# Two reorderings near the end of a fused convolution and MLP kernel: another PSUM bank for one matrix product, and a pair of post steps moved

## The chip, the cores and the metric

The kernel runs on one Trainium2 chip, as the same program on its 8 cores, each on 4 of the 32 images. No core talks to another. The metric is device microseconds of the slowest core, and less is better. Times inside an execution are microseconds from the start of the span of one core, the slowest, as the hardware profiler took it.

## The reference

The input x is (32, 56, 56, 128) in float32. Cut to what matters:

```python
x = x + conv(_ln_c(x))         # layer norm over the 128 channels, 1x1 conv to 64,
                               # 3x3 grouped conv (32 groups), 1x1 conv to 128,
                               # batch norm and relu after each, inner residual
t = x as tokens
t = t + ffn(_ln_t(t))          # _ln_t: layer norm over the channels again

def ffn(x):
    # argmax over four windows of 16 channels (> 0.5) -> nibbles
    # two positions per token, two small MLPs (40-40-40-40): add, sub
    y = where(m_add, mlp_add(x_ge), where(m_sub, mlp_sub(x_ge), x_ge))
    lo, hi = round(y[..0, 25]), round(y[..1, 25]); carry = round(y[..1, last]) > 0.5
    return x with 2 * one_hot(lo) added at 32:48, 2 * one_hot(hi) at 36:52, carry at 40
```

## The kernel before

Each core works through GROUPS = 14 groups (0 to 13) of 7 tiles of 128 tokens (896 tokens, 448 KB). A ring of 7 slots in SBUF holds x and the output. Every engine has one loop over `step`, in which an order written out by hand calls the stages, each for the group `step - n`. The engines are tied by semaphores alone. An engine runs its queue in order, so an instruction that waits holds everything behind it.

The stages of one group, in the order of its life:

- VectorE `stats1`, `moments(n)`; ScalarE `roots(n)` (a square root, L758); VectorE `inverse(n, 0..3)` (reciprocal at L1070, last step at L1082); GpSimd `scales` and `normalise`. One call of moments, roots and inverse serves two norms: the first of group n and the second of group n - 5.
- TensorE `transpose`, `conv1` (L416), `conv2` (L441, into bank `p2`, read by ScalarE's `h2_out`), `conv3` (L456, L465, into `p3`).
- VectorE `residual(g, 0)` (L1090, reads `p3` behind conv3) and `residual(g, 1)` (L1095), then `stats2` (L1034), and the second norm as above.
- VectorE `features(g, 0..6)` (L1116 to L1157) from the norm; for groups 1 to 11 GpSimd does the first part.
- TensorE `features(g)` (three transposes, L482), ScalarE `ft_out` (L723), TensorE `layer0(g, c)` for c = 0, 1, 2 (L505), ScalarE `h0_out(g, c)` (L732), TensorE `layer1(g, c)` (L518), ScalarE `h1_out(g, part)` (L744), TensorE `layer2(g)` (L550; for group 13 `layer2_last`, L532), ScalarE `yt_out` (L752), TensorE `outputs` (one transpose, L564).
- GpSimd `base_pool` (L893: the output's base, seven copies with scale and shift for a group), and VectorE `post(g, 0..7)`: 0 reads TensorE's outputs (`yclip`, L1163), 1 rounds (L1184), 2 and 3 pick (L1187, L1191), 4 builds the one-hot rows (L1194), 5 and 6 add them (L1202), 7 adds the carry (L1206). Groups 1 to 8 are posted in pairs: parts 1 to 7 of (7, 8) run once, under the name of group 8, over 14 tiles. SP's `store` (L337) waits for part 7.

The banks of layer 1. The product is made in three parts, c = 0, 1, 2. Part 0 of groups 0 to 12 lands in bank `p1`, columns 0 to 256; parts 1 and 2 in `pm`. Layer 2 writes its rows `pyt` into `p1` too (columns 0 to 128), and ScalarE copies them out in `yt_out`:

```python
bank, first, n = ((p1, 0, 2 * P), (pm, 2 * P, 2 * P), (pm, P, P))[c]
pyt = p1[0:NB * YROWS, 0:P]
if c == 0 and 1 <= g < GROUPS - 1:
    pe.wait_ge(yt_ready, g)
```

so `layer1(g, 0)` waits until `yt_out(g - 1)` has read `p1`. Bank `p2` belongs to conv2, whose last group, 13, is read by `h2_out(13)` in step 18 (h2_ready 14).

Steps 18 to 21 are the stretch in question. LAST_CONV is 19. In step 18 and before, TensorE runs layer2 of the previous group, layer0(g, 1), layer1(g, 0), outputs of the previous group, layer0(g, 2) for g = step - 8. Step 19 treats group 11, step 20 group 12, step 21 group 13. In step 20 ScalarE's queue begins with `roots(18)`, which serves group 13's second norm and waits for VectorE's `moments(18)`; `h0_out(12, 0)` stands behind it, then `h1_out(11, 1)`, `h0_out(12, 1)`, `yt_out(11)`, `h1_out(12, 0)`, `h0_out(12, 2)`. VectorE's queue in its step 20 begins with features(11, 3..6) and inverse(17), then residual(13, 0), post(9, 0), features(12, 0..6), residual(13, 1), stats2(13), moments(18), post(8, 4..6), and step 21 opens with inverse(18, 0), post(8, 7), inverse(18, 1..3) between posts of groups 9 and 10, and features(13, 0..6).

Of the kernel before, what the change touches and what calls it, by code (L numbers as in the profile page):

```python
# [24 lines left out]
P = 128  # L25
# [58 lines left out]


FIRST_FEATURES = 8


FILLED, FEATURED, DRAINS, LAST_ROWS, LAST_CONV = 6, 9, 14, 16, 19
# [31 lines left out]
def build(nc, x, early, late, out):  # L121
    ctx = ExitStack()
    with ctx:
# [167 lines left out]
        def layer1_rows(g, c):  # L291

            if g == GROUPS - 1:
                bank, first, n = ((p2, 2 * P, 2 * P), (pm, 2 * P, 2 * P), (ph0, 0, P))[c]
            else:
                bank, first, n = ((p1, 0, 2 * P), (pm, 2 * P, 2 * P), (pm, P, P))[c]
            return bank[0:UNITS * U1, first:first + n]

        with nc.Block() as block:
# [62 lines left out]
            def _(pe):  # L362
# [145 lines left out]

                def layer1(g, c):

                    if c == 0 and 1 <= g < GROUPS - 1:
                        pe.wait_ge(yt_ready, g)
                    if c == (2 if g == GROUPS - 1 else 1) and g >= 1:
                        pe.wait_ge(h1_ready, 2 * g)
                    pe.wait_ge(h0_ready, 3 * g + c + 1)
                    lo, n = cols(c)
                    for p in range(2):
                        last = nc.tensor.matmul(layer1_rows(g, c), l1_sb[:, p], h0_sb[:, c, n * p:n * p + n],  # L518
                                                start=(p == 0), stop=(p == 1))
                    last.then_inc(h1_psum, 1)  # L520
# [45 lines left out]
                for step in range(STEPS):  # L566
                    if step < FILLED:
                        at(step - 2, GROUPS, transpose)
                        at(step - 5, GROUPS, conv2, 0)
                        at(step - 5, GROUPS, conv2, 1)  # L570
                        at(step - 3, 1, spread_conv3)
                        at(step - 5, GROUPS, conv2, -1)
                        at(step - 2, KEEP_WARM, keep_warm)
                        at(step - 2, GROUPS, conv1)
                        at(step - 2, KEEP_WARM - 2, keep_warm)
                        at(step - 5, GROUPS, conv3)
                    elif step == FIRST_FEATURES:
                        at(step - 3, GROUPS, conv1)
                        at(step - 5, GROUPS, conv2, 0)
                        at(step - 5, GROUPS, conv2, 1)  # L580
                        at(step - 5, GROUPS, conv2, -1)
                        at(step - 8, GROUPS, features)
                        at(step - 2, GROUPS, transpose)
                        at(step - 5, GROUPS, conv3)
                        at(step - 8, GROUPS, layer0, 0)
                        at(step - 8, GROUPS, layer0, 1)
                        at(step - 8, GROUPS, layer1, 0)
                        at(step - 8, GROUPS, layer0, 2)
                        at(step - 8, GROUPS, layer1, 1)
                        at(step - 8, GROUPS, layer1, 2)  # L590
                    elif step < LAST_ROWS:
                        at(step - 8, GROUPS, features)
                        if step > FILLED:
                            at(step - 3, GROUPS, conv1)
                        at(step - 5, GROUPS, conv2, 0)
                        at(step - 5, GROUPS, conv2, 1)
                        at(step - 5, GROUPS, conv2, -1)
                        at(step - 9, GROUPS, layer2)
                        at(step - 2, GROUPS, transpose)
                        at(step - 2, KEEP_WARM, keep_warm)  # L600
                        at(step - 8, GROUPS, layer0, 0)
                        at(step - 5, GROUPS, conv3)
                        at(step - 8, GROUPS, layer0, 1)
                        at(step - 8, GROUPS, layer1, 0)
                        at(step - 9, GROUPS, outputs)
                        at(step - 8, GROUPS, layer0, 2)
                        if step < LAST_ROWS - 1:
                            at(step - 8, GROUPS, layer1, 1)
                            at(step - 8, GROUPS, layer1, 2)
                    elif step < LAST_CONV:  # L610
                        at(step - 8, GROUPS, features)
                        at(step - 3, GROUPS, conv1)
                        at(step - 5, GROUPS, conv2, 0)
                        at(step - 5, GROUPS, conv2, 1)
                        at(step - 5, GROUPS, conv2, -1)
                        at(step - 9, GROUPS, layer1, 1)
                        at(step - 9, GROUPS, layer1, 2)
                        at(step - 8, GROUPS, layer0, 0)
                        at(step - 5, GROUPS, conv3)
                        at(step - 9, GROUPS, layer2)  # L620
                        at(step - 8, GROUPS, layer0, 1)
                        at(step - 8, GROUPS, layer1, 0)
                        at(step - 9, GROUPS, outputs)
                        at(step - 8, GROUPS, layer0, 2)
                    elif step == LAST_CONV:
                        at(step - 8, GROUPS, features)
                        at(step - 9, GROUPS, layer1, 1)
                        at(step - 9, GROUPS, layer1, 2)
                        at(step - 8, GROUPS, layer0, 0)
                        at(step - 8, GROUPS, layer0, 1)  # L630
                        at(step - 9, GROUPS, layer2)
                        at(step - 8, GROUPS, layer1, 0)
                        at(step - 9, GROUPS, outputs)
                        at(step - 8, GROUPS, layer0, 2)
                        at(step - 7, GROUPS, features)
                        at(step - 8, GROUPS, layer1, 1)
                    elif step == LAST_CONV + 1:
                        at(step - 8, GROUPS, layer0, 0)
                        at(step - 8, GROUPS, layer0, 1)
                        at(step - 9, GROUPS, layer1, 2)  # L640
                        at(step - 9, GROUPS, layer2)
                        at(step - 8, GROUPS, layer1, 0)
                        at(step - 8, GROUPS, layer0, 2)
                        at(step - 9, GROUPS, outputs)
                        at(step - 8, GROUPS, layer1, 1)
                    elif step == LAST_CONV + 2:
                        at(step - 8, GROUPS, features)
                        at(step - 9, GROUPS, layer1, 2)
                        at(step - 8, GROUPS, layer0, 0)
                        at(step - 8, GROUPS, layer0, 1)  # L650
                        at(step - 8, GROUPS, layer0, 2)
                        at(step - 9, GROUPS, layer2)
                        at(step - 8, GROUPS, layer1, 0)
                        at(step - 9, GROUPS, outputs)
                        at(step - 8, GROUPS, layer1, 2)
                        at(step - 8, GROUPS, layer1, 1)
                    elif step == LAST_CONV + 3:
                        layer2_last(0)
                        layer2_last(1)
                        at(step - 9, GROUPS, outputs)  # L660

            @block.scalar
            def _(act):
# [70 lines left out]
                def h1_out(g, part):  # L734
# [2 lines left out]
                        bank, first, lo, n = ((p2, 2 * P, 0, 2 * P), (ph0, 0, 2 * P, P), (pm, 2 * P, 3 * P, 2 * P))[part]  # L737
                        act.wait_ge(h1_psum, 3 * g + part + 1)
                    else:
                        bank, first, lo, n = ((p1, 0, 0, 2 * P), (pm, P, 2 * P, 3 * P))[part]  # L740
                        act.wait_ge(h1_psum, 3 * g + (1, 3)[part])
                    if g >= 1:
                        act.wait_ge(yt_psum, g)
# [215 lines left out]
            def _(dve):  # L959
# [248 lines left out]
                for step in range(STEPS):  # L1208
# [108 lines left out]
                    elif step == LAST_CONV + 1:  # L1317
# [5 lines left out]
                        at(step - 3, GROUPS + BEHIND, inverse, 2)  # L1323
                        at(step - 9, GROUPS, features, 6)
                        at(step - 3, GROUPS + BEHIND, inverse, 3)
                        at(step - 7, GROUPS, residual, 0)
                        at(step - 11, GROUPS, post, 0)
                        at(step - 8, GROUPS, features, 0)
                        at(step - 8, GROUPS, features, 1)
# [8 lines left out]
                        at(step - 7, GROUPS, stats2, 2)  # L1338
                        at(step - 2, GROUPS + BEHIND, odd_stats)
                        at(step - 2, GROUPS + BEHIND, moments)  # L1340
                        at(step - 12, GROUPS, post, 4)
                        at(step - 12, GROUPS, post, 5)
                        at(step - 12, GROUPS, post, 6)
                    elif step == LAST_CONV + 2:
                        at(step - 3, GROUPS + BEHIND, inverse, 0)
                        at(step - 13, GROUPS, post, 7)
                        at(step - 3, GROUPS + BEHIND, inverse, 1)
                        at(step - 12, GROUPS, post, 1)
                        at(step - 3, GROUPS + BEHIND, inverse, 2)
# [181 lines left out]
```

## Time and profile before

| | us |
|---|---|
| median of 3 runs | 160.01 |
| lowest and highest | 159.82, 160.11 |
| the profiled execution | 160.56 |
| its span on the slowest core (core 6) | 158.7 |
| spans of the 8 cores | 157.0 to 158.7 |
| granted TensorE clock of the cores | 0.988 to 0.997 |

A profile gives for each engine the instructions with start and duration, and for the idle time before one the instruction that released it. PE is TensorE's matmul, PEld its weight load, which overlaps the matmul ahead; DVE is VectorE, ACT ScalarE, POOL GpSimd. Ends of matmuls are modelled and overlap the start of the next by some tenths, so the distance between two starts tells more than a duration.

### The profile page before, as it was taken

To read this page: it belongs to the slowest core of one execution; us is meant where nothing else is said; L and a number is where in the kernel's file an instruction comes from. 1 tells how busy PE (TensorE), PEld (TensorE's weight loads), DVE (VectorE), ACT (ScalarE), POOL (GpSimd) and SP (SyncE) were. 2 spreads that over 40 slices of the span, in tenths; PEclk is the share of its full clock that TensorE was granted. 3 is DMA by queue.
4 is the path that set the end of the run, shared out by engine and by line. 5 is a ranking of instruction groups with operands and counts; after the bars stand their busy time and mean duration, and the time that the engine had idled before them with its cause. 6 is when DMAs were issued, how large, how long until landed. Compare 5 with 4: busy or idle time off the path is not lost.

```text
span 158.7 us, 4016 instructions; the slowest of 8 cores (157.0 to 158.7 us)
## 1 busy us (share of the span) xinstructions
PE 144.3 (91%) x1281; PEld 89.2 (56%) x1281; DVE 133.2 (84%) x505; ACT 102.0 (64%) x214; POOL 116.0 (73%) x287
## 2 busy tenths in 40 slices
PE   7968979998689999999999999999999999987950
PEld 3424433455257584857667584857565656765720
DVE  0479787799999998998979998896989797799981
ACT  3038993658667788787878788787744444565720
POOL 8558742443824999898988999898969999985600
PEclk9999999999999999999999999999999999999995
DMA  4767636243270230626042710234021400004284
GB/s 134 142 191 228 166 123 179 61 116 77 103 174 4 49 120 5 167 116 165 14 81 100 269 26 0 63 156 134 4 52 57 178 0 4 0 4 202 89 345 175
DMA packets 6724, 16.95 MB, mean 107 GB/s; under 512 B 944, under 2 KB 2992, under 8 KB 6704
## 3 DMA queue, kind: packets, MB, share of 16 engines
q1 hardware_dynamic: 6560, 16.56, 34.9%
q8 instruction: 10, 0.16, 0.4%
q10 hardware_dynamic: 144, 0.15, 0.3%
q14 instruction: 10, 0.08, 0.2%
HBM read 7.13 MB, written 6.42 MB: 85 GB/s over the span
## 4 chain that ended last, share of the span: by engine, by line
PE 75%; DVE 6%; DMA 5%; ACT 5%; POOL 4%; issue 3%; SPq 1%; POOLq 0%; DVEq 0%; ACTq 0%
PE p L441 17%; PE pm L518 12%; PE p L465 9%; PE p L518 9%; PE p L416 7%; PE pt L397 6%; PE ph L505 5%; PE p L550 4%; DMA xo_sb<-x_dram 3%; POOL z_sb L907 3%; PE p L456 2%; DMA win<-win 2%; ACT zt_sb L675 1%; PE ph L482 1%; ACT win L689 1%
## 5 line engine op out<-in xcount | busy, mean ns | idle before, releaser
L893 POOL TENSOR_SCALAR xo_sb<-xo_sb,rs_sb 128x128 f32<-128x128 f32 x98 | 50.8, 531 | 0.2
L441 PE MATMUL p<-win,late_sb 128*32 128x448 f32 x336 | 34.3, 539 | 1.7 <-issue 1.3
L907 POOL TENSOR_SCALAR z_sb<-xo_sb,rs_sb 128x128 f32<-128x128 f32 x60 | 33.7, 572 | 2.7 <-POOL rs_sb L881 2.7
L877 POOL TENSOR_SCALAR rs_sb<-stats 128x14 f32<-128x14 f32 x19 | 5.0, 263 | 27.5 <-DVE rs_sb L1082 27.4
L732 ACT ACTIVATE h_sb<-ph 123x512 f32<-123x512 f32 (+1 forms) x38 | 19.8, 522 | 7.9 <-PE ph L505 7.6
L441 PEld LDWEIGHTS p<-win,late_sb 128*32 128x32 f32 x336 | 10.8, 109 | 20.9 <-issue 20.5
L689 ACT ACTIVATE win<-p,bn_bias,bn_scale 64x448 f32<-64x448 f32 x28 | 20.1, 719 | 2.9 <-PE p L416 2.4
L518 PE MATMUL pm<-h_sb,late_sb 123*126 123x256 f32 (+1 forms) x108 | 21.3, 336 | 0.0
L1026 DVE BATCH_NORM_STATS2 stats<-xo_sb 128x6 f32<-128x256 f32 x42 | 16.9, 417 | 5.2 <-DMA xo_sb<-x_dram 5.2
L712 ACT ACTIVATE z_sb<-xo_sb,rs_sb 128x128 f32<-128x128 f32 x38 | 17.2, 489 | 5.6 <-POOL rs_sb L881 5.3
L518 PEld LDWEIGHTS pm<-h_sb,late_sb 123*126 123x126 f32 x108 | 17.0, 188 | 3.6 <-issue 2.2
L1090 DVE TENSOR_TENSOR z_sb<-p,z_sb 128x896 f32<-128x896 f32 x14 | 15.2, 1084 | 3.8 <-PE p L465 3.7
L465 PE MATMUL p<-w_sb,h_sb 64*128 64x128 f32 (+1 forms) x224 | 17.4, 277 | 0.0
L699 ACT ACTIVATE h_sb<-p,bn_bias,bn_scale 128x448 f32<-128x448 f32 x14 | 10.1, 724 | 10.1 <-PE p L441 10.1
L1034 DVE BATCH_NORM_STATS2 stats<-xo_sb 128x6 f32<-128x256 f32 x42 | 16.1, 417 | 0.1
L1095 DVE SCALAR_TENSOR_TENSOR xo_sb<-z_sb,xo_sb 128x896 f32<-128x896 f32 x14 | 15.5, 1109 | 0.3
L518 PE MATMUL p<-h_sb,late_sb 123*126 123x256 f32 x56 | 15.0, 390 | 0.9 <-ACT yt_sb L752 0.9
L465 PEld LDWEIGHTS p<-w_sb,h_sb 64*128 64x128 f32 (+1 forms) x224 | 14.7, 174 | 1.7
L397 PE MATMUL pt<-early_sb,z_sb 128*128 128x128 f32 x98 | 13.7, 280 | 1.9 <-POOL z_sb L907 1.9
L416 PE MATMUL p<-zt_sb,early_sb 128*32 128x448 f32 x112 | 13.4, 551 | 1.7 <-ACT zt_sb L675 1.4
L505 PE MATMUL ph<-ft_sb,l_sb 96*123 96x256 bf16 (+1 forms) x76 | 13.8, 263 | 0.8 <-ACT h_sb L732 0.7
L397 PEld LDWEIGHTS pt<-early_sb,z_sb 128*128 128x128 f32 x98 | 10.5, 141 | 6.5 <-issue 4.3
(109 smaller groups left out, 250.8 us busy)
## 6 DMA issues: line engine op xcount, KB each, us to landing
out_dram<-xo_sb SPq DMA_DIRECT2D x14, 448.0 KB, 2.6
xo_sb<-x_dram SPq DMA_DIRECT2D x13, 448.0 KB, 4.1
win<-win SPq DMA_DIRECT2D x24, 114.0 KB, 2.3
late_sb<-late_dram SPq DMA_DIRECT2D x1, 544.0 KB, 5.6
win<-win SPq DMA_DIRECT2D x4, 85.5 KB, 2.2
xo_sb<-x_dram SPq DMA_DIRECT2D x1, 256.0 KB, 3.6
xo_sb<-x_dram SPq DMA_DIRECT2D x1, 192.0 KB, 5.3
early_sb<-early_dram ACTq DMA_DIRECT2D x1, 145.0 KB, 3.8
```

The source lines that it names most:

```text
L397: last = nc.tensor.transpose(pt[:, P * j:P * j + P], z_sb[:, v, j], ident)
L416: last = nc.tensor.matmul(p1[32 * b:32 * b + 32, 0:NH].rearrange("p (j a) -> p j a", j=NJ), w1_sb[:, HALF * h:HALF * h + HALF], zt_sb[:, v ...
L441: last = nc.tensor.matmul(p2[32 * b:32 * b + 32, 0:NH].rearrange("p (k a) -> p k a", k=NK), v2_sb[:, h, dx + 1, HALF * o:HALF * o + HALF], ...
L465: last = nc.tensor.matmul(p3[lo - P * j:hi - P * j, P * j:P * j + P], h2_sb[rows, lo - NH * o:hi - NH * o], w3_sb[rows], start=False, stop ...
L505: last = nc.tensor.matmul(layer0_bank(g, c)[0:UNITS * U0, n * p:n * p + n], l0_sb[:, c, p], ft_sb[:, g % 2, lo:lo + n], start=True, stop=True)
L518: last = nc.tensor.matmul(layer1_rows(g, c), l1_sb[:, p], h0_sb[:, c, n * p:n * p + n], start=(p == 0), stop=(p == 1))
L689: nc.scalar.activation(dst, p1[block, 0:NH].rearrange("p (a k) -> p k a", k=NK), ACT.Relu, scale=bn_scale[block, BN_SCALE1 + h:BN_SCALE1 + ...
L712: last = nc.scalar.activation(z_sb[:, v, j], x_sb[:, v, j], ACT.Identity, scale=rs_sb[:, v, 0, j:j + 1], bias=rs_sb[:, v, 1, j:j + 1])
L732: nc.scalar.activation(h0_sb[:, c, 0:n], layer0_bank(g, c)[0:UNITS * U0, 0:n], ACT.Relu).then_inc(h0_ready, 1)
L893: last = nc.gpsimd.tensor_scalar(o_sb[:, v, j], o_sb[:, v, j], rs_sb[:, w, 2, NJ + j:NJ + j + 1], rs_sb[:, w, 1, NJ + j:NJ + j + 1], ALU.m ...
L907: last = nc.gpsimd.tensor_scalar(z_sb[:, v, j], x_sb[:, v, j], rs_sb[:, v, 0, j:j + 1], rs_sb[:, v, 1, j:j + 1], ALU.mult, ALU.add)
L1026: nc.vector.bn_stats(stats[:, v, 2 * i:2 * i + 2].rearrange("p t s -> p (t s)"), x_sb[:, v, 2 * i:2 * i + 2].rearrange("p t c -> p c t"))
```

## The change

Two edits. First, from group 10 on (`H1_APART = 10`) part 0 of layer 1 goes to `p2`, columns 0 to 256, which conv2 no longer needs, and its waits change from `yt_ready` to `h2_ready` 14 and `h1_ready` 2(g - 1) + 1, that is `h1_out(g - 1, 0)`. `h1_out` reads from there. In step 20 `layer1(12, 0)` goes ahead of `layer2(11)`; ScalarE's order stays. Second, on VectorE the parts 4 to 7 of the pair (7, 8) move within and from steps 20 and 21: part 4 ahead of residual(13, 0), parts 5 to 7 behind it and ahead of post(9, 0). No instruction is added or removed but semaphore waits.

```diff
+H1_APART = 10
 
             if g == GROUPS - 1:
                 bank, first, n = ((p2, 2 * P, 2 * P), (pm, 2 * P, 2 * P), (ph0, 0, P))[c]
+            elif c == 0 and g >= H1_APART:
+                bank, first, n = p2, 0, 2 * P
             else:
                 bank, first, n = ((p1, 0, 2 * P), (pm, 2 * P, 2 * P), (pm, P, P))[c]
...
-                    if c == 0 and 1 <= g < GROUPS - 1:
+                    if c == 0 and 1 <= g < H1_APART:
                         pe.wait_ge(yt_ready, g)
+                    if c == 0 and g >= H1_APART:
+                        pe.wait_ge(h2_ready, GROUPS)
+                        pe.wait_ge(h1_ready, 2 * (g - 1) + 1)
...
                         at(step - 9, GROUPS, layer1, 2)
+                        at(step - 8, GROUPS, layer1, 0)
                         at(step - 9, GROUPS, layer2)
-                        at(step - 8, GROUPS, layer1, 0)
...
-                        bank, first, lo, n = ((p1, 0, 0, 2 * P), (pm, P, 2 * P, 3 * P))[part]
+                        bank, first, lo, n = ((p2 if g >= H1_APART else p1, 0, 0, 2 * P), (pm, P, 2 * P, 3 * P))[part]
...
+                        at(step - 12, GROUPS, post, 4)
                         at(step - 7, GROUPS, residual, 0)
+                        at(step - 12, GROUPS, post, 5)
+                        at(step - 12, GROUPS, post, 6)
+                        at(step - 12, GROUPS, post, 7)
                         at(step - 11, GROUPS, post, 0)
...
                         at(step - 2, GROUPS + BEHIND, moments)
-                        at(step - 12, GROUPS, post, 4)
-                        at(step - 12, GROUPS, post, 5)
-                        at(step - 12, GROUPS, post, 6)
                     elif step == LAST_CONV + 2:
                         at(step - 3, GROUPS + BEHIND, inverse, 0)
-                        at(step - 13, GROUPS, post, 7)
```

## Rows read from the trace of the kernel before

**Rows 1.** Page, part 4: shares of the chain that ended last, by engine

```profile
PE 75%; DVE 6%; DMA 5%; ACT 5%; POOL 4%; issue 3%; SPq 1%; POOLq 0%; DVEq 0%; ACTq 0%
```

**Rows 2.** The chain in order of time: start, length, what; pieces from 145 us

```profile
145.12 1.13 PE p L518 x4
...
155.45 0.17 DVE xo_sb L1206
```

**Rows 3.** Timeline of step 18: start, length, engine, line, [idle before, releaser]

```profile
134.78 1.09 DVE L1090 TENSOR_TENSOR z_sb<-p,z_sb 128x896 f32<-128x896 f32 x1 [0.72 <-PE p L465]
...
135.34 0.26 ACT L752 COPY yt_sb<-p 96x128 f32<-96x128 f32 x1 [1.16 <-PE p L550]
135.66 0.72 PEld L518 LDWEIGHTS p<-h_sb,late_sb 123*126 123x126 f32 x4 [0.24 <-ACT yt_sb L752]
...
136.91 0.20 DVE L1163 TENSOR_SCALAR yclip<-pt 128x42 f32<-128x42 f32 x1 [1.03 <-PE pt L564]
```

**Rows 4.** Timeline of step 19, group 11

```profile
138.94 0.59 ACT L732 ACTIVATE h_sb<-ph 123x512 f32<-123x512 f32 x1
...
139.09 0.63 PE L550 MATMUL p<-h_sb,late_sb 126*32 126x128 f32 x10
...
139.89 0.27 ACT L752 COPY yt_sb<-p 96x128 f32<-96x128 f32 x1
...
140.22 1.13 PE L518 MATMUL p<-h_sb,late_sb 123*126 123x256 f32 x4 [0.49 <-ACT yt_sb L752]
```

**Rows 5.** Timeline of step 20 and the start of step 21, groups 12 and 13

```profile
142.22 0.17 DVE L1062 SCALAR_TENSOR_TENSOR veps<-stats,early_sb 128x14 f32<-128x14 f32 x1
...
142.43 0.21 ACT L758 ACTIVATE std<-veps 128x14 f32<-128x14 f32 x1
...
142.94 0.60 PE L518 MATMUL pm<-h_sb,late_sb 123*126 123x128 f32 x4
...
143.58 0.49 ACT L744 ACTIVATE h_sb<-pm 126x384 f32<-126x384 f32 x1
...
144.12 0.63 PE L550 MATMUL p<-h_sb,late_sb 126*32 126x128 f32 x10 [0.58 <-ACT h_sb L744]
...
144.80 0.26 ACT L752 COPY yt_sb<-p 96x128 f32<-96x128 f32 x1 [0.24 <-PE p L550]
...
146.28 1.05 PE L518 MATMUL pm<-h_sb,late_sb 123*126 123x256 f32 x4
...
146.97 0.15 DVE L1157 TENSOR_SCALAR feat<-picks 128x14 bf16<-128x14 f32 x1
...
147.18 0.22 PEld L482 LDWEIGHTS pt<-ident_bf,feat 128*96 128x96 bf16 x3 [0.24 <-DVE feat L1157]
```

**Rows 6.** Timeline of VectorE behind moments(18), the pair's parts 4 to 7

```profile
142.31 0.62 DVE L1194 TENSOR_TENSOR hot<-early_sb,target 128x448 f32<-128x448 f32 x1
...
142.96 0.82 DVE L1202 SCALAR_TENSOR_TENSOR xo_sb<-hot,xo_sb 128x224 f32<-128x224 f32 x2
...
143.70 0.23 DVE L1070 RECIPROCAL inv<-std 128x14 f32<-128x14 f32 x1
143.85 0.15 DVE L1206 SCALAR_TENSOR_TENSOR xo_sb<-target,xo_sb 128x14 f32<-128x14 f32 x1
143.97 0.17 DVE L1073 SCALAR_TENSOR_TENSOR half_sq<-inv 128x14 f32<-128x14 f32 x1
```

**Rows 7.** VectorE beside GpSimd: timelines, and one line's shortest, median, longest (ns)

```profile
128.03 1.09 DVE L1095 SCALAR_TENSOR_TENSOR xo_sb<-z_sb,xo_sb 128x896 f32<-128x896 f32 x1
...
128.16 1.03 POOL L879 TENSOR_SCALAR rs_sb<-rs_sb 128x14 f32<-128x14 f32 x1
...
109.40 0.36 DVE L1148 TENSOR_TENSOR picks<-picks 128x7 f32<-128x7 f32 x1
...
L1202 DVE SCALAR_TENSOR_TENSOR xo_sb<-hot,xo_sb x4: 383/388/391, 84.2 to 103.2; 128x224 f32<-128x224 f32 x4
...
145.81 3.72 POOL L893 TENSOR_SCALAR xo_sb<-xo_sb,rs_sb 128x128 f32<-128x128 f32 x7
```

## The prediction

> **What bounds the kernel now.** I read the chain that ended last first, then the timeline of all engines from 133 us on, since the change touches nothing before group 10. The chain's shares by engine say that TensorE sets the end over the run [rows 1]. Its last pieces say more: it passes through the first part of layer 1 of group 12, started at 145.12, then TensorE and ScalarE in turn down to the last copy of yt, and the post part of group 13 on VectorE, whose last piece starts at 155.45 [rows 2]. Behind that stands only the last store: the profiled span of 158.7 ends 3.08 after that piece does (155.62). So a microsecond counts only if it moves the start of features(13) on TensorE, 147.18, because everything behind it (ft_out, layer 0, 1, 2 of group 13, outputs) hangs on it in a fixed sequence.
>
> Two things hold features(13) at 147.18, and they are nearly tied. The weight load sat idle 0.24 for VectorE's last feature of group 13 [rows 5]; and TensorE itself was only just done with layer1(12, 1), started at 146.28 [rows 5]. **This decides the reading: either half of the change alone is worth a quarter of a microsecond at most.** With VectorE's half alone features(13) can come forward by the 0.24 of the idle load and then stand behind TensorE's own work; with TensorE's half alone they stand behind VectorE, which gains only what yclip of group 9 gains (0.2, below).
>
> **TensorE's half, group 10.** layer1(10, 0) writes p1 today, where layer 2 of group 9 puts its rows (pyt lies in p1), so it waits for their copy, yt_out(9), 135.34 to 135.60, and starts at 135.66; the weight load's idle time names that copy with 0.24 [rows 3]. In p2 it waits for h2_out(13) and h1_out(9, 0), both long past. I take 0.2 of the 0.24 (a load is partly hidden behind the matmuls ahead of it). outputs(9) moves with it; its own wait, the copy's end at 135.60, stays clear. The bounds are 0 and 0.24.
>
> **Group 11.** layer2(10) starts at 139.09 and takes 0.63; layer1(11, 0) starts at 140.22 after 0.49 idle for the copy [rows 4]. The new waits are for h1_out(10, 0) and for h0_out(11, 0), which ends at 139.53 [rows 4], so it follows at 139.65, 0.57 earlier, and with the 0.2 of group 10 0.77 earlier. The copy (139.89 to 140.16 before, so about 139.95 now) lies beside its 1.13, and outputs(10) stands behind it. This gain reaches ScalarE's h1_out(11, 0), h0_out(11, 2) and ft_out(12), and brings layer0(12, 0) forward by as much, ahead of the root that is spoken of next.
>
> **Group 12.** Today the order is layer1(11, 2) at 142.94 with 0.60; idle 0.58 until h1_out(11, 1) (143.58, 0.49) is done; layer2(11) at 144.12 with 0.63; the copy at 144.80 with 0.26; then layer1(12, 0) at 145.12 [rows 2, 5]. After the change layer1(12, 0) stands in those two holes. Queued behind its wait are layer2(11), outputs(11) and layer1(12, 1), so its wait matters: h0_out(12, 0). On ScalarE that stands behind the root of step 18, which waits for VectorE's moments (142.22, 0.17); the root ran 142.43 to 142.64 [rows 5]. So not TensorE but VectorE's moments is late next. With the 0.2 that VectorE gains (below) the root ends at 142.44, h0_out(12, 0), 0.60 long like its like in [rows 4], at 143.04, and layer1(12, 0) starts 0.05 later at 143.09. From 145.12 to layer1(12, 1) at 146.28 were 1.16 [rows 2, 5], which I split as 0.96 for layer1(12, 0) and 0.20 for layer0(12, 2) and outputs(11). So: layer2(11) at 144.05, done 144.68; copy 144.70 to 144.96; outputs(11) 145.08 (the copy is not hidden here, 0.3 idle remains); layer1(12, 1) 145.16; features(13) 0.90 later as before (146.28 to 147.18 [rows 5]): 146.06. That is 1.12 earlier. h1_out(12, 0) moves behind the copy at 144.96 and has a microsecond of room before its reader.
>
> **VectorE's half.** The pair's post(8, 4) to post(8, 7) cost 0.62, 0.82 for two, and 0.12 to the next issue [rows 6]: about 1.5 between moments(18) and the chain of the last inverse root. They go to two holes: 0.72 before residual(13, 0) (post 4, idle 134.06 to 134.78 for conv3) and 1.03 before yclip of group 9 at 136.91 (posts 5 to 7) [rows 3]. Post 4 needs 0.62 to 0.65 of 0.72: hidden, 0.07 to spare. Posts 5 to 7 begin at 135.87 and need 0.86 (142.96 to 143.97 less 0.15 for the reciprocal between [rows 6]): done at 136.73. yclip(9) can then start when outputs(9) is there, at 136.71. So yclip(9) runs about 0.2 earlier than before and posts cost nothing, but there is no room left: each further tenth goes straight to features(12), residual(13, 1), the statistics, moments, root, and layer1(12, 0). If that cover were gone the whole 1.5 would be paid there.
>
> Behind moments: the reciprocal was at 143.70 behind posts 4 to 6 [rows 6] though the root ended at 142.64; now it starts at 142.47, and features(13) end at 147.12 minus 1.25, 145.87 [rows 5]. That is earlier than TensorE's 146.06, so TensorE decides with 0.1 to 0.2 to spare.
>
> **GpSimd and the queues.** The moved posts now run beside GpSimd's base of groups 10 and 11, before beside nothing. GpSimd's copies can stretch by up to the 1.5, which pushes base(12) and base(13); base(13) began at 145.81 and needed 3.72, done 149.53 [rows 7], against its reader, post(13, 5), one of the last pieces before 155.45 [rows 2]: over 3 us of cover even if all is 1.1 earlier. SP issues the two stores of groups 7 and 8 behind post(8, 7), so at about 136.8 rather than 144.0 [rows 6]; its queue holds nothing else there. No step gives DMA cost on the path.
>
> What does VectorE pay beside GpSimd? At 128.16 a GpSimd operation over only 128x14 took 1.03 beside VectorE's residual part 1 of 1.09 [rows 7], which is no longer than part 0's 1.09 [rows 3]: GpSimd waits, VectorE does not. Four posts of the moved form, two of them beside GpSimd's copies, took 0.383 to 0.391 [rows 7]. The largest stretch of VectorE that I find is an operation over 128x7 of 0.36, where one over 128x14 takes 0.17 [rows 5, 7]: 0.2. The Trainium skill, "SBUF — State Buffer", section "Who interferes with whom", says that a VectorE instruction with two SBUF inputs and a GpSimd instruction that reads SBUF exclude each other for a whole instruction, whichever comes second waiting; the trace agrees for GpSimd as the second, and for VectorE only weakly.
>
> **The sum.** 0 for VectorE's moved posts, and 1.12 at features(13) carried unchanged to the end: layer1(13, 0), outputs(12) and yclip(11) and (12) have their own waits, but VectorE is 1.25 early there and TensorE 1.12. Span 158.7 to 157.6, and with the 1.86 that lie around it the profiled execution from 160.56 to 159.44. That execution is 0.55 above the median of the runs shown, 160.01, so the forecast is 158.9. Bounds from rows: 0.24 of group 10 gone wholly gives 0.92; VectorE stretched once by 0.20 gives the same 0.92; both 0.7; a lag of 0.05 for each extra wait on three TensorE groups takes 0.15. On the other side nothing above 1.25 (VectorE's own gate). This case's own range is 158.7 to 159.4.
>
> **Rivals.** *Partly hidden.* The posts overrun their hole by 0.3 to 0.7 because post 4 and 5 to 7 each meet a GpSimd copy, or conv3 ends earlier on the other cores. For it: only hundredths are spare. Against: the hole of 1.03 [rows 3], and those four posts kept one duration [rows 7]. It moves moments and everything by the same amount: gain 0.4 to 0.8, 159.2 to 159.6. Chance 0.2.
> *Only one half works.* If h0_out(12, 0) or the reciprocal does not come early, because the root is held by something the trace hides, then features(13) stays at one of its two gates: gain 0 to 0.25, 159.8 to 160.0. Chance 0.08.
> *The lock, slower.* Each of the four moved posts comes second to a GpSimd copy of 0.53 (3.72 for seven [rows 7]) and waits for it: up to 2.1. Features(13) would be ready on VectorE at 145.87 + 2.1 = 147.97, 0.85 later than 147.12, and the time 160.9. It decides from an overrun of 1.12 on. It is this mechanism that the skill's page named above states for the second comer. Against it stands the 1.09 residual. Chance 0.05.
> *The forecast*: 0.67.
>
> **How the numbers follow.** About 0.2%, 0.32 us, is what a measurement can tell from no change. Faster by more needs under 159.69: the forecast and the partial case nearly whole, with a little off for what I have not seen: 0.87. Within 0.2%: the one-half case mostly, 0.08. Slower by more: 0.05. The range reaches from 158.5 (1.25 and the runs' own scatter of 0.15) to 159.6, the end of the partly hidden case; beyond it lie about 0.15.
>
> **What the profile after should show.** layer1(10, 0) follows layer0(10, 1) with no wait for yt; layer1(11, 0) follows layer2(10) at once; one hole before yclip(9) nearly gone and it 0.2 earlier; reciprocal right behind the root; layer1(12, 0) at about 143.1 waiting for h0_out(12, 0); 0.3 idle for the copy of yt before outputs(11); features(13) about 146.1. A late yclip(9), or moments later than 142.2, would prove the partial case; a VectorE post of over 0.8 the lock.

## The result and the profile after

The change ran at 159.60 us in the median of 10 runs, the kernel before at 160.05 on the same chips; the ratio is 0.9968, with a 95% interval of 0.9953 to 0.9983. That is 0.5 us faster (0.3 to 0.75), where 1.1 was forecast. The profiled execution has a span of 158.3 against 158.7.

The first view is again the chain's shares by engine, page of the profile after.

```profile
PE 76%; DVE 9%; ACT 5%; issue 3%; DMA 3%; POOL 2%; SPq 0%; POOLq 0%; ACTq 0%
```

VectorE has gone from 6% [rows 1] to 9%. The chain in order of time says where (start, length, engine, tile, line; lines after the edit are up to 6 higher):

```profile
134.92 0.04 DVE z_sb L1096
...
135.93 0.47 DVE xo_sb L1208
...
136.42 0.53 DVE xo_sb L1208
...
136.98 0.32 DVE xo_sb L1212
...
140.23 1.11 DVE xo_sb L1101
...
142.82 0.19 DVE veps L1068
...
143.15 0.59 ACT h_sb L738
...
143.87 1.10 PE p L524 x4
...
145.58 0.27 ACT yt_sb L758
...
155.16 0.17 DVE xo_sb L1212
```

Before, TensorE and ScalarE carried the chain through this stretch. Now it leaves TensorE at residual(13, 0), runs through parts 5, 6 and 7 of the pair's post, features(12), residual(13, 1) and moments(18), and comes back by h0_out(12, 0) into layer1(12, 0). The forecast had named that road as the next late one; what it had wrong is its length. The timeline of step 18, where [rows 3] stood before:

```profile
134.92 1.09 DVE L1096 TENSOR_TENSOR z_sb<-p,z_sb 128x896 f32<-128x896 f32 x1 [0.22 <-PE p L468]
...
135.52 0.73 PEld L524 LDWEIGHTS p<-h_sb,late_sb 123*126 123x126 f32 x4
...
135.93 1.02 DVE L1208 SCALAR_TENSOR_TENSOR xo_sb<-hot,xo_sb 128x224 f32<-128x224 f32 x2
...
136.98 0.32 DVE L1212 SCALAR_TENSOR_TENSOR xo_sb<-target,xo_sb 128x14 f32<-128x14 f32 x1
...
137.22 0.19 DVE L1169 TENSOR_SCALAR yclip<-pt 128x42 f32<-128x42 f32 x1
...
137.41 0.34 DVE L1123 SCALAR_TENSOR_TENSOR cen<-stats,xo_sb 128x14 f32<-128x14 f32 x1
...
137.79 0.39 DVE L1128 TENSOR_TENSOR yv<-cen,rs_sb 128x14 f32<-128x14 f32 x1
```

The weight load of layer1(10, 0) no longer waits for yt, and part 4 has filled its hole (0.22 idle left of 0.72). But parts 5 and 6 take 1.02 for 0.82 and part 7 takes 0.32 for 0.15 [rows 6]; the two small features behind them take 0.34 and 0.39. What they share is GpSimd beside them, here with the last two of its copies by themselves:

```profile
130.72 7.44 POOL L899 TENSOR_SCALAR xo_sb<-xo_sb,rs_sb 128x128 f32<-128x128 f32 x14
...
137.25 0.48 POOL L899 TENSOR_SCALAR xo_sb<-xo_sb,rs_sb 128x128 f32<-128x128 f32 x1
...
137.72 0.44 POOL L899 TENSOR_SCALAR xo_sb<-xo_sb,rs_sb 128x128 f32<-128x128 f32 x1
```

These are the base copies of groups 10 and 11, which end at 138.16. Before they took 6.66:

```profile
130.58 6.66 POOL L893 TENSOR_SCALAR xo_sb<-xo_sb,rs_sb 128x128 f32<-128x128 f32 x14
```

The ends say more than the lengths. The small feature at 137.41 (cen) ends at 137.75, 0.02 behind the end of the copy of 137.25; the one at 137.79 (yv) ends at 138.18, 0.02 behind the end of the next. On all eight cores part 7 ends 0.03 behind a copy's end, and these two 0.02. So each of them began while a copy ran and was done only when that copy was. Steps 19 and 20, where [rows 4, 5] stood:

```profile
138.96 0.63 PE L556 MATMUL p<-h_sb,late_sb 126*32 126x128 f32 x10
...
139.54 1.11 PE L524 MATMUL p<-h_sb,late_sb 123*126 123x256 f32 x4
...
143.03 0.21 ACT L764 ACTIVATE std<-veps 128x14 f32<-128x14 f32 x1 [1.32 <-DVE veps L1068]
...
143.27 0.24 DVE L1076 RECIPROCAL inv<-std 128x14 f32<-128x14 f32 x1 [0.28 <-ACT std L764]
...
143.87 1.10 PE L524 MATMUL p<-h_sb,late_sb 123*126 123x256 f32 x4 [1.02 <-ACT h_sb L738]
...
146.58 0.15 DVE L1163 TENSOR_SCALAR feat<-picks 128x14 bf16<-128x14 f32 x1
...
146.93 0.33 PE L485 MATMUL pt<-ident_bf,feat 128*96 128x128 bf16 x3
```

layer1(11, 0) follows layer2(10) at once, as forecast. The reciprocal follows the root at once, as forecast. Between them lies what the forecast did not have: ScalarE stands 1.32 before the root and TensorE 1.02 before layer1(12, 0), both behind moments(18).

Executions start their last stretch at slightly different times (134.78 here, 134.92 there), so I count from the start of residual(13, 0) on each core and take the median of the 8 cores. In all 13 profiles the eight cores lie within 0.3 of each other in every column.

| us after residual(13, 0) | yclip(9) | moments(18) | reciprocal | features(13) end, VectorE | features(13) start, TensorE | last post piece |
|---|---|---|---|---|---|---|
| before | 2.13 | 7.44 | 8.92 | 12.34 | 12.40 | 20.67 |
| forecast | 1.93 | 7.24 | 7.69 | 11.09 | 11.28 | 19.55 |
| the change | 2.28 | 7.89 | 8.35 | 11.78 | 12.00 | 20.24 |

The forecast row is the prediction's times less 134.78. The miss is 0.35 at yclip(9) and 0.65 at moments, and 0.66 to 0.72 from there to the end.

### The profile page after: what moved, and what is told of

Read it like the earlier page. It is cut to its first block, busy times and chain, and to the rows that moved or that the text cites. A ratio compares the mean times of both kernels' runs of the same rounds, so it can differ in the third digit from the quotient of the medians.

```text
span 158.3 us, 4017 instructions; the slowest of 8 cores (156.4 to 158.3 us)
## 1 busy us (share of the span) xinstructions
PE 144.7 (91%) x1281; PEld 89.5 (57%) x1281; DVE 134.0 (85%) x505; ACT 101.7 (64%) x214; POOL 117.9 (74%) x287
## 3 DMA queue, kind: packets, MB, share of 16 engines
HBM read 7.13 MB, written 6.42 MB: 86 GB/s over the span
## 4 chain that ended last, share of the span: by engine, by line
PE 76%; DVE 9%; ACT 5%; issue 3%; DMA 3%; POOL 2%; SPq 0%; POOLq 0%; ACTq 0%
PE p L444 18%; PE pm L524 10%; PE p L468 9%; PE p L524 7%; PE p L419 7%; PE pm L369 6%; PE pt L400 6%; PE ph L508 5%; PE p L556 3%; DMA win<-win 3%; PE p L459 2%; ACT win L695 2%; POOL z_sb L913 2%; DVE xo_sb L1101 1%; DVE stats L1040 1%
## 5 line engine op out<-in xcount | busy, mean ns | idle before, releaser
L899 POOL TENSOR_SCALAR xo_sb<-xo_sb,rs_sb 128x128 f32<-128x128 f32 x98 | 51.6, 539 | 0.2
L913 POOL TENSOR_SCALAR z_sb<-xo_sb,rs_sb 128x128 f32<-128x128 f32 x60 | 34.5, 588 | 2.7 <-POOL rs_sb L887 2.7
L681 ACT COPY zt_sb<-pt 128x896 f32<-128x896 f32 x14 | 12.6, 902 | 2.6 <-PE pt L400 2.5
```

Source lines behind the costliest of these rows:

```text
L899: last = nc.gpsimd.tensor_scalar(o_sb[:, v, j], o_sb[:, v, j], rs_sb[:, w, 2, NJ + j:NJ + j + 1], rs_sb[:, w, 1, NJ + j:NJ + j + 1], ALU.m ...
L913: last = nc.gpsimd.tensor_scalar(z_sb[:, v, j], x_sb[:, v, j], rs_sb[:, v, 0, j:j + 1], rs_sb[:, v, 1, j:j + 1], ALU.mult, ALU.add)
```

## The experiments

The theory from here on: GpSimd's base copies and VectorE's operations with two operands in SBUF slow each other, both ways, and the change moved VectorE's work beside them. The rivals: the posts' waits for one another cost the time; the loss is TensorE's, in the new waits; GpSimd's copies are a load of their own.

**e1, VectorE's half alone.** The change's VectorE part on the kernel before.

> VectorE's edit alone: parts 4 to 7 of the pair's post moved, layer 1 as before. Theory (beside GpSimd's base copies the moved posts and the features behind them take longer than their holes, so moments(18) come 0.45 late): moments late as in the changed kernel, reciprocal still 0.4 earlier than before since no post stands ahead of it, features(13) end about 0.4 earlier on VectorE; TensorE's own order allows features(13) only 0.2 earlier than before. Gain 0 to 0.25 us. Rival (posts cost what they cost before, and the loss lies on TensorE, in the wait of layer1(12, 0)): moments not later than before, gain 0.25.

**e2, TensorE's half alone.** The change without the edits of VectorE's order.

> TensorE's edit alone: part 0 of layer 1 in conv2's bank from group 10 on and ahead of layer2(11), VectorE's posts where they were. Theory: yclip(9) and moments(18) 0.1 to 0.2 earlier than before (no posts in the holes), layer1(12, 0) at about 143.1 after moments, but features(13) stay bound by VectorE behind the posts: gain 0.1 to 0.25 us. Rival (TensorE's part brings the whole measured gain): 0.45.

**e3, the posts split.**

```diff
                         at(step - 12, GROUPS, post, 5)
-                        at(step - 12, GROUPS, post, 6)
-                        at(step - 12, GROUPS, post, 7)
...
                         at(step - 2, GROUPS + BEHIND, moments)
+                        at(step - 12, GROUPS, post, 6)
                     elif step == LAST_CONV + 2:
                         at(step - 3, GROUPS + BEHIND, inverse, 0)
+                        at(step - 13, GROUPS, post, 7)
```

> The changed kernel with part 6 of the pair's post back behind moments(18) and part 7 back behind the reciprocal; parts 4 and 5 stay in the two holes. Theory: part 5 alone fits in the hole before yclip(9) (0.4 of 1.0), so yclip(9) and moments(18) come 0.1 to 0.2 earlier than before instead of 0.45 later; part 6 lies in VectorE's wait for the root. Gain over before 0.9 to 1.1 us, about 0.5 better than the changed kernel. Rival (the loss is TensorE's wait or the extra semaphore waits): gain 0.45 as the changed kernel.

**e4, GpSimd's base of group 11 cut.** Six of its seven copies are left out, so the output of those tiles is wrong.

```diff
-                    for j in range(half) if part == 0 else range(half, NJ):
+                    tiles = range(half) if part == 0 else range(half, NJ)
+                    if g == 11:
+                        tiles = range(0) if part == 0 else range(NJ - 1, NJ)
+                    for j in tiles:
```

> The changed kernel with six of the seven base copies of group 11 on GpSimd left out (tiles 0 to 5 of group 11 keep their old content), so GpSimd is idle while posts 5 to 7 and the start of features(12) run. Theory (GpSimd stretches VectorE): the two one-hot posts back to 0.82, part 7 back to 0.15, residual(13, 0) to moments(18) at most 7.3 us instead of 7.9; gain 0.9 to 1.1 us over before. Rival (the posts' own waits for one another cost the time): residual(13, 0) to moments(18) stays 7.9, gain 0.45.

**e5, the same cut in the kernel before.**

> Control: the kernel before with the same six base copies of group 11 left out (tiles 0 to 5 of group 11 keep their old content). Theory (the copies cost only because the moved posts lie beside them): VectorE stands in its two holes there anyway, residual(13, 0) to moments(18) stays 7.4, the time moves by 0 to 0.1 us. Rival (GpSimd's copies are a load of their own, whatever VectorE does): faster by 0.3 us or more here too, and then the run with the change and the cut owes that much to the cut.

**e6, the base moved, nothing left out.** base(11) waits for features(12), base(12) goes behind scales(18).

```diff
-                        pool.wait_ge(feat_steps, N_FEAT * g + F_READ)
+                        pool.wait_ge(feat_steps, N_FEAT * (12 if g == 11 else g) + F_READ)
...
-                        if step < DRAINS + 3:
-                            for part in range(2):
-                                base_pool(2 * step - 22, part)
-                            for part in range(2):
-                                base_pool(2 * step - 21, part)
-                        else:
-                            at(step - 5, GROUPS, base_pool, 0)
-                            at(step - 5, GROUPS, base_pool, 1)
+                        for g in {15: (8, 9), 16: (10,), 17: (11,), 18: (12, 13)}.get(step, ()):
+                            base_pool(g, 0)
+                            base_pool(g, 1)
```

> The changed kernel with nothing left out, but GpSimd's base of group 11 waits until features(12) have read the output and the base of group 12 follows behind scales(18), so GpSimd is idle beside posts 5 to 7 and the first parts of features(12). Theory: residual(13, 0) to moments(18) falls from 7.9 to 7.2 as with the cut, gain over before 0.9 to 1.1 us, less up to 0.2 if the last posts meet the base of group 13. Rival (the cut gained by having less GpSimd work, not by its place): gain stays at 0.45.

**e7, e6 with the posts split as in e3.**

> The same with part 6 of the pair's post behind moments(18) and part 7 behind the reciprocal. Theory: with GpSimd out of the way the posts cost nothing in their holes, so splitting them adds at most 0.1 to the other: moments at 7.1, reciprocal at 7.7. Gain 0.9 to 1.2 us. Rival (the two remedies add up, 0.3 each): gain over 1.4.

**e8, conv2's bank from group 12 on.**

```diff
-H1_APART = 10
+H1_APART = 12
```

> The changed kernel with conv2's bank for layer 1 only from group 12 on, so groups 10 and 11 wait for the copy of yt as before. Theory (layer1(12, 0) waits for h0_out(12, 0), which stands behind the root and moments(18), so TensorE's gain in groups 10 and 11 is slack): outputs(9) 0.2 later is hidden behind the posts; gain within 0.1 us of the changed kernel's 0.45. Rival (groups 10 and 11 carry their 0.7): the gain is lost, time as before or slower.

**e9, the change again**, on the chip of e10 and e11.

> The change as it is, beside the next two on one chip. Both theories: gain over before 0.3 to 0.6 us, residual(13, 0) to features(13) on TensorE 12.0 us against 12.4 before.

**e10, only part 4 moved.** Parts 5 and 6 stay behind moments(18), part 7 behind the reciprocal.

> The changed kernel with parts 5, 6 and 7 of the pair's post back behind moments(18); only part 4 fills its hole ahead of residual(13, 0). Theory (the second hole costs more than it hides while GpSimd copies beside it): yclip(9) at 1.9 and moments(18) at 7.2 us behind residual(13, 0), reciprocal at 8.2 behind parts 5 and 6, features(13) at 11.7 against 12.0 for the change; gain over before 0.6 to 0.8 us. Rival (a filled hole is never worse than an empty one): gain smaller than the change's.

**e11, e3's posts, and only the wait of e6's base(11)**, so base(12) follows it at once.

> Parts split as in the best run, GpSimd's base of group 11 waits for features(12), but base(12) follows it at once, ahead of scales(18). Theory: moments(18) at 7.1 and reciprocal at 7.6 us behind residual(13, 0) as in the best run, but base(12) now copies until about 10.9, beside the inverse root and the first features(13), whose small two-input operations stretch by 0.2 to 0.4: features(13) at 11.4 to 11.6 instead of 11.2. The tail behind it loses its 0.2. Gain over before 0.8 to 1.0 us. Rival (small operations don't meet GpSimd's copies): features(13) at 11.2 and gain 1.2.

What was measured, in the same distances (medians of 8 cores), with the ratio to the kernel before on the same chip:

| | yclip(9) | moments | recip. | f(13) VectorE | f(13) TensorE | last piece | ratio, 95% interval |
|---|---|---|---|---|---|---|---|
| e1 VectorE's half | 2.30 | 7.88 | 8.33 | 11.77 | 12.39 | 20.62 | 1.0014, 1.0000 to 1.0029 |
| e2 TensorE's half | 1.86 | 7.21 | 8.82 | 12.24 | 12.30 | 20.57 | 1.0008, 0.9992 to 1.0024 |
| e3 posts split | 1.86 | 7.40 | 7.98 | 11.48 | 11.54 | 19.81 | 0.9957, 0.9934 to 0.9981 |
| e4 base(11) cut | 1.95 | 7.17 | 7.63 | 11.06 | 11.28 | 19.52 | 0.9931, 0.9907 to 0.9956 |
| e5 before, cut | 2.13 | 7.34 | 8.82 | 12.25 | 12.39 | 20.62 | 1.0001, 0.9982 to 1.0021 |
| e6 base moved | 1.95 | 7.13 | 7.59 | 11.02 | 11.25 | 19.69 | 0.9950, 0.9925 to 0.9974 |
| e7 moved, split | 1.86 | 7.08 | 7.54 | 10.97 | 11.20 | 19.64 | 0.9933, 0.9909 to 0.9957 |
| e8 group 12 only | 2.29 | 7.83 | 8.28 | 11.73 | 11.95 | 20.18 | 0.9963, 0.9942 to 0.9985 |
| e9 the change | 2.30 | 7.89 | 8.35 | 11.78 | 12.00 | 20.24 | 0.9973, 0.9956 to 0.9990 |
| e10 part 4 only | 1.86 | 7.41 | 8.43 | 11.87 | 11.92 | 20.19 | 0.9977, 0.9955 to 0.9999 |
| e11 split, base(11) late | 1.86 | 7.09 | 7.54 | 11.25 | 11.30 | 19.58 | 0.9922, 0.9893 to 0.9951 |

**e4 and e5 decide.** The timeline of e4 (its slowest core), in the stretch where the change had 1.02, 0.32, 0.34 and 0.39:

```profile
135.91 0.81 DVE L1211 SCALAR_TENSOR_TENSOR xo_sb<-hot,xo_sb 128x224 f32<-128x224 f32 x2
...
136.75 0.19 DVE L1215 SCALAR_TENSOR_TENSOR xo_sb<-target,xo_sb 128x14 f32<-128x14 f32 x1
...
136.85 0.19 DVE L1172 TENSOR_SCALAR yclip<-pt 128x42 f32<-128x42 f32 x1
...
137.03 0.17 DVE L1126 SCALAR_TENSOR_TENSOR cen<-stats,xo_sb 128x14 f32<-128x14 f32 x1
...
137.23 0.17 DVE L1131 TENSOR_TENSOR yv<-cen,rs_sb 128x14 f32<-128x14 f32 x1
...
142.03 0.17 DVE L1071 SCALAR_TENSOR_TENSOR veps<-stats,early_sb 128x14 f32<-128x14 f32 x1
...
143.08 1.10 PE L524 MATMUL p<-h_sb,late_sb 123*126 123x256 f32 x4 [0.25 <-ACT h_sb L738]
...
146.14 0.33 PE L485 MATMUL pt<-ident_bf,feat 128*96 128x128 bf16 x3
```

With GpSimd's copies gone from this stretch, the posts and the small features shown have their old length to 0.04, and the schedule is near the forecast's: 0.02 later at yclip(9), 0.07 earlier at moments(18), the same to a hundredth at features(13). That last agreement is partly luck, as two small errors cancel there (below). The posts' waits for one another are the same instructions in e4, so that rival falls. The same cut in the kernel before moves features(13) by 0.01 and the ratio stays at 1.0001: GpSimd's copies are no load of their own. They cost time because VectorE now works where it had stood idle. Moments(18) do come 0.10 earlier in e5 (7.34 for 7.44), so the kernel before already paid a tenth where its features(12) met the last copy; TensorE's own work hid it.

**e6: the place, not the amount.** Nothing is left out, and features(13) come at 11.25, as in e4. On core 6 posts 5 and 6 take 0.81; but GpSimd's work has gone to the end:

```profile
134.43 0.81 DVE L1203 SCALAR_TENSOR_TENSOR xo_sb<-hot,xo_sb 128x224 f32<-128x224 f32 x2
...
143.00 7.62 POOL L899 TENSOR_SCALAR xo_sb<-xo_sb,rs_sb 128x128 f32<-128x128 f32 x14
```

Its last post piece stands 8.44 behind features(13) (19.69 less 11.25), against 8.24 in e4: 0.2 is given back where the last groups' posts meet the base of groups 12 and 13. Timed, 0.9950, which is 0.8 us, a little under the 0.9 that was expected at least; the interval (0.4 to 1.2) holds both that and the rival's 0.45, so it is the distances in the traces that decide here.

**e1 and e2: neither half is faster.** Both intervals reach 1.0, and features(13) gain 0.01 and 0.10, while together they gain 0.40. Moments come at 7.88 in e1, where TensorE is as before, and at 7.21 in e2, which has all of its new waits. So the lateness belongs to VectorE's half, and the rival that put the loss on TensorE falls. In e1 (core 6) the weight load of features(13) has no idle time noted any more, and TensorE's own matmuls hold the transposes; in e2 (core 6) it waits for VectorE's last feature:

```profile
146.13 0.40 PEld L482 LDWEIGHTS pt<-ident_bf,feat 128*96 128x96 bf16 x3
...
146.34 0.33 PE L482 MATMUL pt<-ident_bf,feat 128*96 128x128 bf16 x3
```

```profile
145.30 0.22 PEld L485 LDWEIGHTS pt<-ident_bf,feat 128*96 128x96 bf16 x3 [1.22 <-DVE feat L1163]
145.30 0.37 PE L485 MATMUL pt<-ident_bf,feat 128*96 128x128 bf16 x3 [0.81 <-DVE feat L1163]
```

**e8: groups 10 and 11 carried nothing.** With their waits for yt back, features(13) are at 11.95, no later than the change's 12.00. Moments set layer1(12, 0), so what was won ahead of it (0.77 in the forecast, 0.82 on core 6) was slack. That holds for this schedule; with moments at 7.1 it was not tried.

**e3, e7, e11: a better version.** Part 5 alone fits in the hole, part 6 lies in the wait for the root. e3 gains 0.86 at features(13), and 0.7 us timed where 0.9 to 1.1 was expected. Its moments come at 7.40, not at 7.2 to 7.3, as the base copies still lie beside features(12). e7, with them moved, adds little to e6, as the theory said: 0.05. In e11 base(12) copies beside the inverse root and features(13), and there, in core 6, is the same stretch again, now of features(13):

```profile
141.38 3.59 POOL L899 TENSOR_SCALAR xo_sb<-xo_sb,rs_sb 128x128 f32<-128x128 f32 x7
...
142.03 0.27 DVE L1123 SCALAR_TENSOR_TENSOR cen<-stats,xo_sb 128x14 f32<-128x14 f32 x1
...
142.34 0.21 DVE L1128 TENSOR_TENSOR yv<-cen,rs_sb 128x14 f32<-128x14 f32 x1
...
144.86 0.22 PEld L485 LDWEIGHTS pt<-ident_bf,feat 128*96 128x96 bf16 x3 [0.55 <-DVE feat L1163]
```

That core has features(13) at 11.51, the other seven at 11.25 to 11.36; the expected 11.4 to 11.6 was met on one core only. In the median e11 loses 0.10 to e7 there and wins 0.16 back behind it, for a last piece at 19.58. It ran at 158.83 us against 160.02, over 6 executions, and has the best ratio, 0.9922. That is a gain of 1.25 us, above the expected 0.8 to 1.0 and nearer to the rival's 1.2, with an interval (0.8 to 1.7) that holds both. It beats both kernels, but it is not told apart from e3, e4, e6 and e7 by the intervals.

**e10: missed.** Moments came at 7.41, not 7.2, and features(13) at 11.92, not 11.7. Part 4 alone beside the copies delays them (they end 2.8 or more behind the start of residual(13, 0), before 2.45), so that they still lie beside features(12). Gain 0.37, not 0.6 to 0.8, no different from the change's 0.43 on that chip. So parts 5 to 7 in their hole are worth neither gain nor loss as things stood.

## Why the prediction was wrong

**TensorE's half, right in its times.** layer1(10, 0) and layer1(11, 0) moved as worked out: 0.71 and 4.62 after residual(13, 0) on core 6, against 0.88 and 5.44 before. It was right too that these gains end at the root and that moments are late next. That they are then worth nothing was not drawn from it; e8 shows it. One term here was short: from layer1(12, 0) to features(13) the sum has 2.97 (143.09 to 146.06), the trace 3.06 (143.87 to 146.93), and 3.06 in e4 too (143.08 to 146.14). In e4 this 0.09 is made up by moments 0.07 early, which is the luck spoken of above.

**"Posts cost nothing": the step that failed.** The prediction gave posts 5 to 7 0.86 of a hole of 0.84, from rows in which GpSimd stood idle, and took the price of GpSimd's copies from a row in which GpSimd was the one that waited. The four posts that "kept one duration" were read too kindly as well. Two of them lie beside a GpSimd operation over 128x14 that took 0.45, where its like at 144.83 took 0.22. The other two follow at once on a residual of 1.08 on VectorE, and the two GpSimd operations over 128x128 beside each took 2.01 together (from 85.08 and from 102.70), where the median of that line is 0.448 each: in all four GpSimd was again the one that waited.

From start to next start, parts 5 and 6 took 1.05 (135.93 to 136.98) against 0.84 in e4, and part 7 took 0.24 against 0.10: the 0.35 at yclip(9). From yclip(9) to moments(18) it was 5.60 (137.22 to 142.82) against the 5.31 of before (136.91 to 142.22) on which the forecast stood, 0.29 more; cen and yv alone took 0.34 and 0.39 where e4 has 0.17 for each. The whole 0.29 lies ahead of the next feature, as from there to moments it is 4.72 in both kernels (138.10 to 142.82, 137.50 to 142.22). On core 6 that is 0.37 and 0.29, the 0.66 at moments. Each further tenth did go straight to layer1(12, 0), as the text said, one for one.

The prediction did bound a single stretch at 0.2; there were five, of 0.1 to 0.2 each: parts 5, 6 and 7, cen and yv. It saw that the copies would be stretched by the moved posts, and took that as free because base(13) had over 3 us to its reader. It was not free: the longer copies end 3.24 after the start of residual(13, 0) instead of 2.46 (137.24 less 134.78), well into features(12), which before began at 2.25 and met them only at its start. So one overlap made the next.

**The rival "partly hidden"** (chance 0.2) is nearest to what happened: a gain of 0.5 in its 0.4 to 0.8, and 159.60 at the upper end of its 159.2 to 159.6. Its reason, posts that meet GpSimd's copies, is the one e4 shows. But it is half the account. The posts overran their hole by 0.35, which it says moves everything by the same amount; the other 0.3 at moments came from features(12), which it does not name. Its part 4 cost nothing: 0.61 on core 6, 0.72 on three of the cores, hidden on all. The forecast needed all four posts to meet nothing, in a stretch where GpSimd copied without a stop from 130.58 to 137.24.

**The lock, slower,** did not come as a time: no post waited for a copy of 0.53 in full, and none took over 0.8 (parts 5 and 6 took 0.47 and 0.53). Its mechanism did come: part 7, cen and yv each ended just behind a copy that was running when they began. What it had wrong is the size, for they waited for the rest of a copy, 0.1 to 0.2, and not for the whole. The Trainium skill, "SBUF — State Buffer", section "Who interferes with whom", says that a VectorE instruction with two SBUF inputs contends with a GpSimd instruction that reads SBUF, and calls this an exclusive lock. The trace agrees, with those ends 0.02 to 0.03 behind the copies' and with a copy of 0.57 beside parts 6 and 7 (from 136.69) where the last copy has 0.44. By the prediction's own terms this case would also have cost a little more than it says, as TensorE hangs on the same moments: 146.06 and 2.1 make 148.16, 0.98 late and not 0.85.

**"Half of the change alone is worth a quarter at most"** was right as a bound, and with it the near tie of the two gates. The 0.24 of the idle weight load was no gain for VectorE's half: e1 got 0.01. In both kernels features(13) follow layer1(12, 1) by 0.9 (146.28 to 147.18 before, 145.45 to 146.34 in e1 on core 6). That load waited under matmuls that were still running, and did not hold the next ones. VectorE's own gate of 1.25 is 1.23 by its rows (143.70 to 142.47); nothing rests on the difference.

**GpSimd's base(13) and the stores** were hidden as said: base(13) ends at 149.22, the stores of the pair start at 137.33.

## What to carry to other kernels

A hole on one engine is only as wide as the shared resources in it: before work is moved there, ask what the neighbour does in that very window, and take the work's price from a row where the same neighbour runs. If moved work stretches the neighbour, follow the neighbour's later end too, even when its own reader is far off. And where two engines gate one instruction within a tenth, move both or neither; a weight load's idle time is not a gain until the matmuls ahead of it end earlier.

## What the runs showed of the hardware

VectorE's operations with two operands in SBUF can grow beside GpSimd's 128x128 copies: 128x14 from 0.17 to 0.34 and 0.39, a pair of 128x224 from 0.81 to 1.02, and the 14 copies in turn from 6.66 to 7.44. Not every one grows. In the same window two features over 128x7 took 0.15 to 0.16 each, and the one-hot product over 128x448 took 0.61 on five cores and 0.72 on three. In the change's profile the operations over 128x14 that grew ended 0.02 to 0.03 behind the end of a copy, on every core, so what they pay seems to depend on when in a copy they begin. No run varied that alone. The growth is some 0.1 to 0.2 at each of these sizes, so for small operations on a critical chain it doubles the price.
